# Own buffers for the experts' rows and weights, and the last batch's gathered rows fetched early and summed on VectorE, in a linear-attention plus top-1 experts kernel

### What is the reference?

```
xn  = layernorm(x)
q, k, v = xn @ Wq.T, xn @ Wk.T, xn @ Wv.T            # 8 heads of 128
A   = (q . k) * scale * exp(G[t] - G[s]) * lam[level(t, s)]   # causal, 256 x 256
att = layernorm(concat_heads(A @ v) @ Wo.T + xn) * ln_g + ln_b
xr  = xn * rsqrt(mean(xn^2) + eps) * rms_w
e   = argmax(softmax(xr @ gate_w.T));  s = max(softmax(...))
ffn = (silu(xr @ W1[e] + b1[e]) @ W2[e] + b2[e]) * s
out = x + att + ffn
```

### Which lines change?

`xs`, `xf` and `w1cur` become buffers of their own, and the wait for `av_done` ahead of the first tile loads goes. For the last batch (31), GpSimd issues the four gathers inside `body(31)`, right behind those of batch 30, into a new buffer `last`, with the slots read from `slot` itself. GpSimd's fetch and finish of batch 31 behind `body(31)` go. VectorE adds the scored gathered rows and the bias `lnb` to `base` before the batch's layer-norm statistics (`last_rows`), and after the normalisation multiplies by the gain and adds (`last_sum`). SyncE stores the rows of batch 15 when two of these steps are done and those of batch 31 at the end.

```diff
+        last = sb("last", [P, 4, D])
...
-        xs = eflat[:, 0:NS * XW].rearrange("p (k d) -> p k d", k=NS)
-        xf = eflat[:, 528:528 + 2 * D].rearrange("p (k d) -> p k d", k=2)
-        w1cur = eflat[:, 1024:1024 + 2 * F].rearrange("p (k f) -> p k f", k=2)
+        xs = sb("xs", [P, NS, XW])
+        xf = sb("xf", [P, 2, D])
+        w1cur = sb("w1cur", [P, 2, F])
...
@@ block.sync
             for q in range(SENDS):
                 sp.wait_ge(row_out[q], 16 * (HALF - SENT0 - (SENDS * (HALF - SENT0) - NT > SENDS - 1 - q)))
-            sp.wait_ge(av_done, 3 * HALF)
             for q in range(NS):
                 sp.dma_start(xs[:, q, :], rows_tiles[:, q, :]).then_inc(xs_in[q], 16)
...
             store(NB - 2, NB // 2 - 1, 0, True)
-            store(NB - 1, NB // 2 - 1, 1, True)
+            sp.wait_ge(last_step, 2)
+            sp.dma_start(out_dram[:, bass.ds(NB - 2, 2), :], base[:, 1, 2:4, :]).then_inc(base_out[1], 16)
+            sp.wait_ge(last_step, 7)
+            sp.dma_start(out_dram[:, bass.ds(2 * NB - 2, 2), :], base[:, 1, 0:2, :]).then_inc(base_out[1], 16)
+            sp.wait_ge(base_out[1], 16 * NB)
@@ block.vector
+            def last_rows():
+
+                dve.wait_ge(base_in[1], 16 * NB)
+                for n, t in ((1, NB - 2), (0, 2 * NB - 2)):
+                    for q in range(2):
+                        dve.wait_ge(last_in[2 * n + q], 16)
+                        part = base[:, 1, 2 * n + q, :]
+                        nc.vector.scalar_tensor_tensor(out=part, in0=last[:, 2 * n + q, :], scalar=score[:, t + q:t + q + 1], in1=part,
+                                                       op0=ALU.mult, op1=ALU.add).then_inc(last_step, 1)
+                dve.wait_ge(last_step, 4)
+                nc.vector.tensor_tensor(base[:, 1, 0:2, :], base[:, 1, 0:2, :], twice(lnb), ALU.add).then_inc(last_step, 1)
+
+            def last_sum():
+                dve.wait_ge(ln_step, 4 * NB)
+                dve.wait_ge(y_done, NB)
+                nc.vector.tensor_tensor(y[:], y[:], twice(lng), ALU.mult).then_inc(last_step, 1)
+                dve.wait_ge(last_step, 6)
+                nc.vector.tensor_tensor(base[:, 1, 0:2, :], base[:, 1, 0:2, :], y[:], ALU.add).then_inc(last_step, 1)
...
             body(NB - 1, 1, left=0)
+            last_rows()
             statistics(NB - 1)
             normalise(NB - 1)
+            last_sum()
@@ block.gpsimd
+            def fetch_last():
+
+                for q, t in enumerate((2 * NB - 2, 2 * NB - 1, NB - 2, NB - 1)):
+                    nc.gpsimd.indirect_dma_start(out=last[:, q, :], out_offset=None, in_=y_dram,
+                                                 in_offset=bass.IndirectOffsetOnAxis(ap=slot[:, t:t + 1], axis=0)).then_inc(last_in[q], 16)
...
                 if half:
                     fetch_rows(b - 1)
+                    if isinstance(b, int) and b == NB - 1:
+                        fetch_last()
...
             body(NB - 1, NB // 2 - 1, 1, True, more=False)
-            fetch_rows(NB - 1)
-            finish(NB - 1, NB // 2 - 1, 1, True)
```

More of the change, by code:

```diff
@@ L371, in build @@
         scored = sem("scored")
+        last_step = sem("last_step")
         res_done = sem("res_done")
@@ L387, in build @@
         got_in = [sem(f"got_in{q}") for q in range(4)]
+        last_in = [sem(f"last_in{q}") for q in range(4)]
         base_in, base_out = [base_in0, base_in1], [base_out0, base_out1]
@@ L1113, in normalise, with twice @@
                 nc.vector.tensor_scalar(y[:, 1, :], o[:, 1, :], omean[:, 1:2], orstd[:, 1:2], ALU.subtract, ALU.mult).then_inc(y_done, 1)
+            def last_rows():
[14 more added lines that the diff above has]
+                nc.vector.tensor_tensor(base[:, 1, 0:2, :], base[:, 1, 0:2, :], y[:], ALU.add).then_inc(last_step, 1)
+            def twice(t):
+                return t[:].rearrange("p (a d) -> p a d", a=1).broadcast_to([P, 2, D])
             def body(b, k, first=False, left=NB, stats=False, sorting=iter(())):
```

### What did one profiled run look like?

How to read it: one execution, slowest core, us unless ns; L and a number is a source line. 1 busy time by engine, 2 the same in 40 slices (tenths; PEclk the granted TensorE clock), 3 DMA queues, 4 the chain that set the end, 5 groups by cost and what they waited for, 6 DMA issues and landing times.

```text
span 838.4 us, 24753 instructions
## 1 busy us (share of the span) xinstructions
PE 786.7 (94%) x7083; PEld 715.3 (85%) x7085; DVE 576.2 (69%) x1372; ACT 552.8 (66%) x1646; POOL 400.6 (48%) x637
## 2 busy tenths in 40 slices
PE   6898998999999999979999999899999999999993
PEld 6797888888888888869999999788899899999883
DVE  3227998888878877754555555676787887787861
ACT  2347777888888887745554555676676777776761
POOL 0011446777677666530000000257666777776775
PEclk9669999999999999999999999999999999999997
DMA  8212355433333342232222222023333323333331
GB/s 265 73 45 81 87 138 154 126 102 101 105 109 114 99 125 79 73 98 55 58 62 58 60 60 60 24 77 88 98 91 107 94 84 88 106 90 107 94 96 38
DMA packets 101593, 76.90 MB, mean 92 GB/s; under 512 B 9400, under 2 KB 91309, under 8 KB 101555
## 3 DMA queue, kind: packets, MB, share of 16 engines
q1 hardware_dynamic: 97459, 67.91, 28.8%
q0 software_dynamic: 4096, 8.53, 3.6%
HBM read 41.54 MB, written 34.86 MB: 91 GB/s over the span
## 4 chain that ended last, share of the span: by engine, by line
PE 68%; DVE 10%; DMA 10%; issue 5%; ACT 4%; SPq 1%; DVEq 1%; POOL 0%; ACTq 0%; POOLq 0%
PE acc L684 11%; PE arg L739 9%; PE misc L545 6%; PE misc L547 5%; PE misc L546 5%; DMA gates_by_part<-pg 5%; PE arg L656 5%; PE acc L749 4%; PE sc L545 4%; PE misc L749 4%; DMA val<-gates_by_part 4%; PE sc L546 4%; PE sc L547 4%; PE acc L585 3%; ACT expo L878 2%
## 5 line engine op out<-in xcount | busy, mean ns | idle before, releaser
L878 ACT ACTIVATE expo<-arg,negG 128x128 f32<-128x128 f32 x768 | 209.1, 385 | 61.2 <-PE arg L656 59.7
L684 PE MATMUL acc<-u,att 128*128 128x128 f32 x1536 | 189.5, 277 | 0.0
L684 PEld LDWEIGHTS acc<-u,att 128*128 128x128 f32 x1536 | 179.4, 192 | 0.2
L934 ACT ACTIVATE att<-arg,b1t 128x128 f32<-128x128 f32 x288 | 82.3, 369 | 84.4 <-PE arg L739 84.4
L1086 DVE TENSOR_TENSOR att<-sc,expo 128x512 f32<-128x512 f32 x192 | 123.1, 683 | 12.9 <-ACT expo L878 11.3
L802 ACT CAST z_p<-misc 128x512 fp32r<-128x512 f32 x128 | 75.2, 587 | 56.3 <-PE misc L547 48.8
L1039 DVE TENSOR_TENSOR z_p<-misc,z_p 128x512 fp32r<-128x512 f32 x128 | 85.3, 686 | 32.2 <-ACT z_p L802 31.7
L1322 POOL COPY xnb<-xn_all 128x256 f32 (+1 forms) x32 | 13.3, 416 | 191.0 <-DMA y_by_slot<-got 173.4
L656 PEld LDWEIGHTS arg<-val,level 117*128 117x128 f16 x2144 | 64.9, 96 | 20.9 <-issue 19.1
L739 PE MATMUL arg<-att,expo 128*128 128x128 f32 x576 | 81.6, 286 | 1.2 <-DVE att L1250 1.1
L545 PE MATMUL sc<-z_p,xT_p 128*128 128x512 f32 x192 | 81.8, 426 | 0.4 <-DVE att L1086 0.3
(11 more groups left out here) (156 smaller groups left out, 1677.0 us busy)
## 6 DMA issues: line engine op xcount, KB each, us to landing
values_by_level<-p SPq DMA_DIRECT2D x32, 435.4 KB
val<-values_by_level SPq DMA_DIRECT2D x32, 435.4 KB
rows_by_slot<-rowst SPq DMA_DIRECT2D x3, 1584.0 KB, 9.0
expo<-rows_by_slot SPq DMA_DIRECT2D x72, 66.0 KB, 1.8
y_by_slot<-got SPq DMA_DIRECT2D x72, 64.0 KB, 1.6
out<-base SPq DMA_DIRECT2D x32, 128.0 KB, 1.9
wstage<-in_w SPq DMA_DIRECT2D x1, 2048.0 KB, 11.9
base<-in_x SPq DMA_DIRECT2D x32, 64.0 KB, 1.9
```

The lines of the kernel that those rows point to most:

```text
L684: mm = nc.tensor.matmul(acc[:, qt, :], att[:, n, h, :], u[:, ks, h * D:(h + 1) * D], start=(h == 0 and n < 2), stop=(h == H - 1 and n != 1))
L878: ins = nc.scalar.activation(expo[:, m, h, :].rearrange("p (a c) -> p a c", a=2), arg[:, :, h, :], ACT.Exp, bias=negG[:, k, ks, h:h + 1])
L934: nc.scalar.activation(hT[:, q % 2, t * P:(t + 1) * P], arg_bank[q % 2][:, t * P:(t + 1) * P], ACT.Silu, bias=b1t[:, bass.ds(e, 1), t]).th ...
```

### What were the times without the change?

| | |
|---|---|
| time before, median of 3 runs | 836.67 us (836.38 to 841.11) |
| profiled execution: its time / its span | 840.17 us / 838.4 us |
| granted TensorE clock, mean | 0.971 of full speed |
| busy: PE / PEld / DVE / ACT / POOL | 786.7 / 715.3 / 576.2 / 552.8 / 400.6 us |
| chain that ended last | PE 68%, DVE 10%, DMA 10%, issue 5%, ACT 4% |
| `out<-base`, 128 KB, issue to landing | median 1.9 us |
| `got<-y_by_slot` gathers, issue to landing (740 us to the end) | 2.5 / 2.6 / 4.7 us (min / median / max) |

### What was expected?

The prediction took the kernel's end to be bound by a serial chain from the last product through VectorE and GpSimd's finish to the last store. 836.67 - 4.5 - 0.1 = 832.1 us, seam counted 0; range 830.6 to 834.3.

### What happened to the run time?

The edit saved 0.83% of the run time.

| | before | after |
|---|---|---|
| time, median | 836.6 us (835.96 to 841.11, 6 runs) | 830.57 us (828.35 to 832.73, 6 runs) |
| ratio of the times, 95% interval | | 0.9917 (0.9893 to 0.9940) |
| profiled execution: its time / its span | 840.17 / 838.4 us | 830.76 / 829.0 us |
| granted TensorE clock, mean | 0.971 | 0.974 |
| busy: PE / DVE / ACT / POOL | 786.7 / 576.2 / 552.8 / 400.6 us | 788.9 / 578.7 / 552.1 / 394.6 us |

The kernel is 0.6 to 1.1% faster; the medians differ by 6.0 us. Of the 9.4 us between the two spans, 1.8 us lie ahead of the last TensorE product and 7.6 us (13.84 - 6.23) behind it. The second part is the better measure of the change: in three traces whose kernels all end as the kernel before does it took 13.84 us each, while their spans differ by 3.5 us (838.4, 837.0 and 834.8 us), all of it ahead of the last product.

What follows compares the result with a forecast made beforehand.

Steps and rivals of the forecast that it cites:

- a serial chain: Kernel end: last product, VectorE's statistics and normalisation, GpSimd's finish, last store issued at 832.97; now near 828.45, 4.5 us earlier.
- 0.1 us for a single store: Kernel end: one store instead of two, 0.1 us off the time.
- The term of 4.6 us: Kernel end: 4.5 us from the earlier last store plus 0.1 us for one store instead of two.
- The seam: Entry to the experts stage: the wait taken away isn't the last one; separate buffers bring at most hundredths, counted 0.
- The rival: Experts stage: moved buffers slow 72 tiles by 0.1 us each, costing 7.2 us, giving 839.3 us; no separate chance given.
- The preparation: Before the last batch's statistics: gathers in at 820.3, VectorE's five operations end near 823.2, before 824.55.
- slide by 3.7 us: GpSimd's finish of batch 30 moves from 814.89 to about 818.6; its store still lands ahead of the last one.

Runs made afterwards that it cites:

- The end of the change alone: Changed kernel with the experts' tiles back in the attention's buffer and SyncE's wait for av_done kept: 830.17 us against 838.36 us before, ratio 0.9909.

### Why was the prediction wrong, and what it had right?

- **The main cause of the gain.** The kernel before ended with GpSimd, not with the store that its GpSimd operations released. Each engine closes with a DRAIN, an instruction that returned behind the engine's last operation in every trace, and the span ended some 0.2 us after the last DRAIN. GpSimd's last operation ended 7.96 us after the last TensorE product (832.48 against 824.52), and its closing DRAIN returned 5.65 us after that, 3.2 us after the last store had landed (838.13 against 834.90). The change takes all of GpSimd's work off the end: its last operation stands 2.5 us before the last product (820.26 against 822.73), its DRAIN is over at 825.9, and the last store, landed at 828.55, sets the end. From the last product to the end of the span that is 13.84 us before and 6.23 us after, 7.6 us less.
- **The step that failed.** The prediction took the end of the kernel to be bound by a serial chain through GpSimd's finish to the last store, counted how much earlier that store would be issued (4.5 us) and subtracted it, with 0.1 us for a single store. The issue did come 4.5 us earlier, measured from the normalisation (5.93 us before, 1.39 us after). But what stands behind the issue was carried over as fixed. The profile before showed the gap: the last store's issue ended at 833.44, a store lands 1.9 us after its issue starts, and the span ended at 838.4, so some 3.5 us had no owner. Two experiments show that 3.2 us of it were a wait for GpSimd's DRAIN. A second store appended to the kernel before, 1.8 us long, moved nothing (ratio 0.9999, 13.84 us again from the last product to the end). One GpSimd operation of 0.18 us, put at the end of the changed kernel, cost 3.9 us.
- **The size.** The term of 4.6 us should have been 7.6 us. The forecast was 832.1 us with a lower bound of 830.6 us, and 830.57 us were measured. That it lies so near the bound is luck: with 7.6 us the same sum gives 829.1 us, and the comparison, with medians 6.0 us apart, has an interval of about 5 to 9 us. The end of the change alone, over more runs of the kernel before, gave a ratio of 0.9909 (0.9893 to 0.9925), which is 7.6 us.
- **The seam was right.** The prediction counted nothing for the experts' own buffers and the wait taken away, since SyncE is busy with the base loads until after the product. With that part alone the ratio was 0.9995 (0.9983 to 1.0007). The rival, an experts stage slower by 0.1 us a tile, did not appear.
- **The preparation fits.** The prediction put the last gather's issue ahead of GpSimd's finish of batch 30 and VectorE's five operations before the statistics; in the changed kernel's trace they end 1.4 us before. It's a narrow fit: with the end alone, and with the late GpSimd operation added, the same operations took longer, beside GpSimd, and ended 0.3 us before. The prediction let GpSimd's finish of batch 30 slide by 3.7 us. Measured from the last product it slid by 3.7 us in these two traces and by 2.1 us in that of the changed kernel (it began 9.63 us ahead of the product before, 5.95 and 5.96 us in these two, 7.52 us in the changed kernel), though GpSimd's and VectorE's code of this stretch is the same in all three: a spread between executions. With the gathers issued after the finish, the statistics waited for them and 3.1 us were lost.
- **What stays open.** The profiled executions differ by another 1.8 us ahead of the last product (824.52 against 822.73). The kernel before with the second store had it at 821.00, the one with the seam alone at 823.16, the one with the end alone at 823.32, so this is spread of executions and not put down to the change. Why GpSimd's DRAIN takes 5.65 us, and whether its having issued indirect DMAs at all makes it so, was not tried.

### What carries over to other kernels?

Subtract the landing time of the last store from what is left of the span behind its issue; if more than a few tenths of a microsecond remain (0.4 us did in the changed kernel, 3.5 us before), look at the closing line of each engine's sequencer, for an engine without visible work can set the end. Here GpSimd needed 5.65 us from its last operation to the return of its DRAIN, so its last operation had to stand that much before the last store's landing, and any operation left on it behind that point, however small, costs in full. Work that doesn't hang on the last product is best fetched and summed before it, but only if its data is there: late, it holds up what follows it in the queue (3.1 us with the gathers issued 8 us later).

### What did the runs show of the hardware?

GpSimd's closing DRAIN, in the closing line of each trace, returned 5.65 us after its last operation in the kernel before, in the changed one, with the end of the change alone, with its seam alone and with a second store behind the last, and 5.63 us after it where one GpSimd operation was added at the end of the changed kernel and where its last gathers came later. VectorE's returned with its last operation (826.76 against 826.71 us), SyncE's took 7 ns. It is not the landing of a gather that GpSimd's waits for: where the last gather landed at 824.72 us the DRAIN returned at 828.82, and where it had landed at 816.66 us, 8.7 us before GpSimd's last operation ended, the delay was the same 5.63 us. Nor does every DRAIN of GpSimd take that long. The one that opens the kernel before, ahead of any indirect DMA, took 0.17 us, and returned 0.05 us after the last of the four small fills beside it:

```profile
L1489 POOLq DRAIN  x1: 172/172/172, 0.3 to 0.3; - x1
```

The Trainium skill, in "VectorE: DVE Perf Modes", section "The DRAIN you can't avoid", says that the boilerplate DRAINs of the preamble and postamble take about 12 ns, constant, on all five engines. The DRAINs here stand on lines of the kernel, so the page may mean others. The opening ones of the other four engines (7 to 10 ns) and SyncE's closing one are of that size; GpSimd's closing one is not.

VectorE's fused operation of 128 columns took longer beside GpSimd's adds. These are the rows of its line with the end of the change alone, where GpSimd was busy through all four, and with the last gathers issued behind the finish, where GpSimd was idle (shortest, median, longest in ns):

```profile
L1129 DVE SCALAR_TENSOR_TENSOR base<-last,score,base x4: 593/752/809, 819.9 to 821.8; 128x128 f32<-128x128 f32 x4
```

```profile
L1128 DVE SCALAR_TENSOR_TENSOR base<-last,score,base x4: 347/350/352, 823.6 to 825.3; 128x128 f32<-128x128 f32 x4
```

Twice the time for the same operation (four of them took 2.68 us against 1.60 us in the changed kernel) is what narrowed the fit of the preparation from 1.4 to 0.3 us. The Trainium skill, in "SBUF — State Buffer", section "Who interferes with whom", has a VectorE instruction with two SBUF inputs and a GpSimd instruction that reads SBUF contend for a shared pair of ports, which is an exclusive lock. These rows agree with it, and so does the changed kernel's trace, where three of the four took 340 to 343 ns, one of them as GpSimd's last add began, and the one that ran mostly beside that add took 818 ns; no run tested the contention by itself.
